# TensorE turns 384 scores of the first half in three pieces of 128, and VectorE sums the other 64

## The chip, the cores and the metric
One NeuronCore of a Trainium2 chip runs the kernel. The metric is the device time of one execution in microseconds, the median of several runs. The profile is of one further execution.

## The reference
The input has 16 sequences of 512 tokens of 128 numbers. Each layer-normalised token goes to two branches, which are added to the token:

```python
q, k, v = (xn @ w + b for w, b in projections)      # 16 heads of 8
scores = einsum('bhsd,bhskd->bhsk', q, k_win) * SCALE   # window of 7 neighbours
attn = softmax(where(valid, scores, -inf))
attention = einsum('bhsk,bhskd->bhsd', attn, v_win) @ w_o + b_o
h = gelu(einsum('nd,erd->enr', xn, W1))             # 8 experts, rank 64
experts = top-2 of (2 * einsum('enr,edr->ned', h, W2)), weighted by a softmax of the gates
out = x + attention + experts
```

A score is a sum of 8 products (one head). All is float32.

## The kernel before
The 8192 tokens lie 64 to a partition, in order. They are worked in `GROUPS` = 8 groups of 8 positions (`GROUP`); a group of 8 x 128 tokens is worked in two halves of `HALF` = 4 positions. The loop over t = 0 to 7 is written out in full, and each engine has its own program of it; semaphores tie them. Pass t does the attention of group t, the hidden layer of the experts for group t + 1, the projections for t + 2 and the normalisation for t + 3.

For half h of group t:

- VectorE (`products`, L748) multiplies q, from the bank `qbank[h]`, with the 7 neighbouring k into `prod[h]`: 7 x 512 = 3584 numbers per partition. Seen as scores, these are `HALF * WH` = 448 groups (`WH` = 7 x 16 = 112) of 8 products each.
- The sums over 8 are made in two ways. Half 1: VectorE reduces all 448 (`scores`, L757). Half 0: TensorE (`scores_T`, L980) takes for each of the 4 positions 8 transposing matmuls of 112 columns, eight elements apart, that accumulate into `chain[0]`: 112 rows of 128 columns, the summed scores turned. ScalarE copies them into `scT` (L577), and TensorE turns them back with 4 transposes into `qbank[0]` (`scores`, L988).
- VectorE takes maximum (L776) and subtracts it (L782), half 0 and then half 1; ScalarE takes the exponential (L559); VectorE sums (L790) and inverts (L794); GpSimd multiplies (L413, `probabilities`).
- VectorE weights v with them into `prod[h]` again (L802); TensorE sums over the window by transposing matmuls (`attention_out`, L1056, 28 for a half) and projects (`project_out`, L1064).

VectorE's order in a pass: first products, the low parts of `x_hi`/`x_lo` for t + 2 (L683), second products, reduce of half 1, the maxima and subtractions, the sums, statistics for t + 4 (L665), weighting of half 0, the choice of experts for t + 2 (12 small operations), weighting of half 1. The products of a half wait until TensorE has read the weighted ones of the pass before out of the same `prod`. For t = 7 the weighting is cut into 4 parts per half.

TensorE's order in a pass: `attention_out` of half 1 of t - 1, `project_out` of half 0, `scores_T`, `project_out` of half 1, `scores`, `gates_T` of t + 1 (L1037), projections for t + 2 (L939), expert products (L1002), hidden layer (L1024), `attention_out` of half 0, the rest of the hidden layer, transposes for t + 3 (L922).

GpSimd multiplies the gates into `hid` (L424), makes the gates from the choice (L389, L405), and adds the results. The gates go to DRAM and come back spread over partitions (`spread_gates`). ScalarE evicts the projections (L519 and next) between the exponentials.

Of the kernel before, what the change touches and what calls it, by code (L numbers as in the profile page):

```python
# [6 lines left out]
BATCH, SEQ, DIM = 16, 512, 128  # L7
HEADS, HEAD_DIM = 16, 8
WINDOW, REACH = 7, 3
# [4 lines left out]
P = 128  # L14
# [11 lines left out]
HALF = GROUP // 2  # L26
# [7 lines left out]
HD = HALF * DIM  # L34
WH = WINDOW * HEADS
HW = HALF * HEADS
CHUNKS = EXPERTS * RANK // P
PER_CHUNK = P // RANK
GW = GROUP * EXPERTS
# [38 lines left out]
def active(n):  # L78

    return not isinstance(n, int) or 0 <= n < GROUPS  # L80
# [7 lines left out]
def attention_and_experts(nc, x, w_proj, b_proj, bv, wo, bo, w1, w2, const, out):  # L88
    f32, f32r = mybir.dt.float32, mybir.dt.float32r
    ALU, ACT, AX = mybir.AluOpType, mybir.ActivationFunctionType, mybir.AxisListType.X  # L90
# [4 lines left out]
    with ExitStack() as ctx:  # L95
        def sb(name, shape, dt=f32):
            return ctx.enter_context(nc.sbuf_tensor(name, shape, dt))
# [4 lines left out]
        def sem(name):  # L102
            return ctx.enter_context(nc.semaphore(name))
# [8 lines left out]
        wp_hi, wp_lo = (sb(f"wp_{x}", [P, W_ALL], f32r) for x in ("hi", "lo"))  # L112
        w1_hi, w1_lo = (sb(f"w1_{x}", [P, CHUNKS * P], f32r) for x in ("hi", "lo"))
        w_out = sb("w_out", [P, DIM])
        w2_sb = sb("w2_sb", [P, CHUNKS, DIM])
        bias_r = sb("bias_r", [P, B_ALL], f32r)
# [13 lines left out]
        prod = [sb(f"prod{h}", [P, WINDOW, HD]) for h in range(2)]  # L130
        sc = [sb(f"sc{h}", [P, HW, WINDOW]) for h in range(2)]
        smax = [sb(f"smax{h}", [P, HW]) for h in range(2)]
        srec = [sb(f"srec{h}", [P, HW]) for h in range(2)]
        ssum = [sb(f"ssum{h}", [P, HW]) for h in range(2)]
        scT = sb("scT", [P, HD])
        oT_sb = [sb(f"oT_sb{h}", [P, HD]) for h in range(2)]
        y_sb = oT_sb
        hid = sb("hid", [P, 2 * CHUNKS, HD])
# [41 lines left out]
        qbank = [pb("qbank0"), pb("qbank1")]  # L180
        chain = [pb("chain0"), pb("chain1")]
# [7 lines left out]
        ident = const_sb[:, C_IDENT:C_IDENT + P]  # L189
# [48 lines left out]
        s_scT = sem("s_scT")  # L238
        s_scT_sb = sem("s_scT_sb")
        s_score = [sem("s_score0"), sem("s_score1")]  # L240
        s_mask = sem("s_mask")
        s_max = sem("s_max")
        s_dif = sem("s_dif")
# [20 lines left out]
        def spread(a, *dims):  # L264

            return bass.AP(a.tensor, a.offset, [list(a.ap[0]), *map(list, dims)])
# [61 lines left out]
        def _(pool):  # L328
# [81 lines left out]
            def probabilities(t, h):  # L410

                pool.wait_ge(s_rec, 2 * t + h + 1)
                nc.gpsimd.tensor_tensor(sc[h][:], sc[h][:],  # L413
                                        spread(srec[h][:, 0:1], [1, HW], [0, WINDOW]),
                                        ALU.mult).then_inc(s_prob, 1)
# [40 lines left out]
        def _(act):  # L456
# [117 lines left out]

            def scores_in(t):
                act.wait_ge(s_scT, t + 1)
                act.activation(scT[0:WH, :], chain[0][0:WH, :], ACT.Copy).then_inc(s_scT_sb, 1)  # L577

            def halo_end_in():

# [73 lines left out]
        def _(dve):  # L654
# [99 lines left out]
            def scores(t):  # L754

                dve.wait_ge(s_qk, 2 * t + 2)
                nc.vector.tensor_reduce(qbank[1][:, 0:HALF * WH],  # L757
                                        spread(prod[1][:, 0, 0:1], [HEAD_DIM, HALF * WH], [1, HEAD_DIM]),
                                        AX, ALU.add).then_inc(s_score[1], 1)

            def maximum(t, h):
                dve.wait_ge(s_score[h], t + 1)
                s = qbank[h][:, 0:HALF * WH]
                masks = []
                if isinstance(t, int) and t == 0 and h == 0:
                    masks = [(j, 0, REACH - j, 0) for j in range(REACH)]
                if not active(t + 1) and h == 1:
                    masks = [(HALF - 1 - i, WINDOW - REACH + i, WINDOW, 1) for i in range(REACH)]
                for i, (j, a, b, side) in enumerate(masks):
                    part = s[:, j * WH + a * HEADS:j * WH + b * HEADS]  # L770
                    ins = nc.vector.tensor_scalar(part, part, edge[side], None, ALU.add)
                    if i == len(masks) - 1:
                        ins.then_inc(s_mask, 1)
                        dve.wait_ge(s_mask, side + 1)

                nc.vector.tensor_reduce(  # L776
                    spread(smax[h][:, 0:1], [HEADS, HALF], [1, HEADS]),
                    spread(s, [WH, HALF], [1, HEADS], [HEADS, WINDOW]), AX, ALU.max).then_inc(s_max, 1)
# [43 lines left out]
            def body(t, odd):  # L822
                if active(t) and past(t, 1):
                    products(t, 0)
                if active(t + 2) and past(t, 1):
                    low_part(t + 2, odd)
                if active(t):
                    if past(t, 1):
                        products(t, 1)
                        scores(t)  # L830
                    for h in range(2):
                        maximum(t, h)
                        less_maximum(t, h)
                    if not past(t, 1):
                        choose(1)
                    for h in range(2):
                        total(t, h)
                        inverse(t, h)
                if active(t + 4):
                    statistics(t + 4)  # L840
                if active(t):
                    weighted(t, 0, parts=1 if active(t + 1) else LAST_PARTS)
                if active(t + 2):
                    choose(t + 2)
                if active(t):
                    weighted(t, 1, parts=1 if active(t + 1) else LAST_PARTS)
# [17 lines left out]
            for j in range(HALO):  # L864
                last = nc.vector.bn_stats(halo_rows[0][:, j, :], XH[:, j, :])
# [46 lines left out]
        def _(pe):  # L912
# [55 lines left out]
            def scores_T(t):  # L968


                pe.wait_ge(s_qk, 2 * t + 1)
                if past(t, 1):
                    pe.wait_ge(s_oT_sb, 2 * t - 1)
                else:
                    pe.wait_ge(s_gT_sb, 1)
                for j in range(HALF):
                    for d in range(HEAD_DIM):
                        p = bass.AP(prod[0][:].tensor, j * WINDOW * DIM + d,
                                    [list(prod[0][:].ap[0]), [HEAD_DIM, WH]])
                        last = nc.tensor.matmul(chain[0][0:WH, j * P:(j + 1) * P], p, ident,  # L980
                                                is_transpose=True, start=d == 0, stop=d == HEAD_DIM - 1)
                last.then_inc(s_scT, 1)

            def scores(t):

                pe.wait_ge(s_scT_sb, t + 1)
                for j in range(HALF):
                    last = nc.tensor.transpose(qbank[0][:, j * WH:(j + 1) * WH],  # L988
                                               scT[0:WH, j * P:(j + 1) * P], ident[0:WH, 0:WH])
                last.then_inc(s_score[0], 1)  # L990

            def experts_out(t, h):
# [171 lines left out]
```

## Time and profile before

| | us |
|---|---|
| median of 3 runs (lowest, highest) | 294.89 (294.69, 295.21) |
| the profiled execution | 293.56 |
| its span, from the first to the last instruction | 291.8 |
| PE / PEld busy | 270.4 / 253.8 |
| DVE busy | 255.9 |
| POOL busy | 211.3 |
| ACT busy | 175.6 |

PE is TensorE's matmuls, PEld its loads of the stationary operand, which overlap them, DVE is VectorE, ACT ScalarE, POOL GpSimd. Busy times are of the whole span; which engine another waits for changes from the start through the middle to the end, so they say only where to look.

### The profile page before, as it was taken

The page shows a single profiled execution, that of the slowest core. Times are in us where ns is not written, and L with a number is a line of the kernel's source. Part 1 is how long each engine was busy: PE and PEld are TensorE (multiplying, and loading weights), DVE is VectorE, ACT ScalarE, POOL GpSimd, SP SyncE. Part 2 cuts the span into 40 slices and gives each one's busy share as a digit, 9 for nine tenths or more (in the row PEclk, how much of TensorE's full clock was granted, in tenths as well). Part 3 has the DMA queues.
Part 4 walks back from the last instruction along what each step waited for, and adds up shares of the span by engine and source line. Part 5 has one row for each costly group of instructions (what it writes and reads, how often), then busy time and mean ns, then how long its engine had stood idle before and what let it go on. Part 6 is the DMA issues. An engine that isn't in the chain of part 4 may idle for free.

```text
span 291.8 us, 5357 instructions
## 1 busy us (share of the span) xinstructions
PE 270.4 (93%) x1992; PEld 253.8 (87%) x1992; DVE 255.9 (88%) x341; ACT 175.6 (60%) x431; POOL 211.3 (72%) x246
## 2 busy tenths in 40 slices
PE   2979888997879999999999999999999999999985
PEld 2877678986769989998899889998999899999975
DVE  3867699989997999998899989997999789999993
ACT  1088973993629854894749763985576463844300
POOL 2864427889699999779995999566877689739510
PEclk9979999999999999999999999999999999999979
DMA  6644229001910590158002940257015600590102
GB/s 197 210 136 136 93 73 216 5 0 47 218 32 1 166 201 0 51 147 171 0 1 81 200 88 0 79 124 163 3 73 150 145 2 0 133 224 12 72 0 75
DMA packets 13542, 27.18 MB, mean 93 GB/s; under 512 B 1230, under 2 KB 3020, under 8 KB 13516
## 3 DMA queue, kind: packets, MB, share of 16 engines
q1 hardware_dynamic: 12108, 25.82, 35.1%
q10 hardware_dynamic: 1408, 1.01, 1.2%
q8 instruction: 16, 0.26, 0.4%
q14 instruction: 10, 0.08, 0.1%
HBM read 22.37 MB, written 4.46 MB: 92 GB/s over the span
## 4 chain that ended last, share of the span: by engine, by line
PE 70%; DMA 10%; DVE 9%; POOL 4%; ACT 3%; issue 2%; SPq 1%; POOLq 0%; ACTq 0%
PE ybank L1002 16%; PE chain L1056 15%; PE front L1024 10%; PE front L939 7%; DMA spread_gates<-gates_dram 7%; PE chain L980 6%; PE ybank L1064 4%; PE chain L1024 3%; POOL hid L424 3%; PE chain L939 3%; PE front L922 2%; DMA prod<-in_x_dram 2%; PE front L936 2%; DVE prod L748 1%; DVE qbank L757 1%
## 5 line engine op out<-in xcount | busy, mean ns | idle before, releaser
L424 POOL TENSOR_TENSOR hid<-hid,spread_gates 128x512 f32<-128x512 f32 x64 | 84.7, 1356 | 18.2 <-DMA spread_gates<-gates_dram 15.5
L748 DVE TENSOR_TENSOR prod<-qbank,KV 128x3584 f32<-128x3584 f32 x16 | 62.2, 3889 | 10.0 <-PE chain L1056 7.6
L802 DVE TENSOR_TENSOR prod<-sc,KV 128x3584 f32<-128x3584 f32 (+1 forms) x22 | 63.9, 2929 | 1.6 <-POOL sc L413 1.6
L1002 PEld LDWEIGHTS ybank<-w_sb,hid 128*128 128x128 f32 x512 | 59.7, 192 | 0.7
L1002 PE MATMUL ybank<-w_sb,hid 128*128 128x128 f32 x512 | 59.7, 275 | 0.0
L1056 PE MATMUL chain<-const_sb,prod 128*128 128x128 f32 x448 | 53.3, 278 | 4.2 <-DVE prod L802 4.2
L1056 PEld LDWEIGHTS chain<-const_sb,prod 128*128 128x128 f32 x448 | 51.1, 144 | 6.2 <-DVE prod L802 2.2
L413 POOL TENSOR_TENSOR sc<-sc,srec 128x448 f32<-128x448 f32 x16 | 26.9, 1686 | 17.5 <-DVE srec L794 17.5
L535 ACT ACTIVATE hid<-front 128x512 f32<-128x512 f32 x48 | 28.5, 598 | 11.7 <-PE front L1024 8.1
L567 ACT ACTIVATE oT_sb<-chain 128x512 f32<-128x512 f32 x16 | 9.6, 598 | 40.4 <-PE chain L1056 40.4
L757 DVE TENSOR_REDUCE qbank<-prod 128x448 f32<-128x3584 f32 x8 | 31.1, 3894 | 0.2
L339 POOL TENSOR_TENSOR group_mean<-group_st 128x8 f32<-128x8 f32 x8 | 16.0, 2006 | 19.4 <-DVE group_st L665 19.3
L980 PE MATMUL chain<-const_sb,prod 128*112 128x128 f32 x256 | 29.3, 273 | 0.0
L980 PEld LDWEIGHTS chain<-const_sb,prod 128*112 128x112 f32 x256 | 28.5, 174 | 0.0
L519 ACT ACTIVATE KV<-front 128x256 f32<-128x256 f32 x48 | 19.7, 410 | 6.7 <-PE front L939 5.7
L1024 PE MATMUL front<-x_hi,w_lo 128*128 128x512 f32 x48 | 20.2, 421 | 0.1
L559 ACT ACTIVATE sc<-qbank 128x448 f32<-128x448 f32 x16 | 16.5, 1034 | 5.2 <-DVE qbank L782 5.1
L1024 PE MATMUL front<-x_hi,w_hi 128*128 128x512 f32 x48 | 19.0, 395 | 0.0
L1024 PE MATMUL front<-x_lo,w_hi 128*128 128x512 f32 x48 | 18.9, 394 | 0.0
L577 ACT ACTIVATE scT<-chain 112x512 f32<-112x512 f32 x8 | 4.8, 598 | 23.2 <-PE chain L980 23.2
L339 POOL TENSOR_TENSOR group_rstd<-group_rstd,const_sb 128x8 f32<-128x8 f32 x24 | 16.8, 699 | 1.9
L380 POOL TENSOR_TENSOR X<-X,oT_sb 128x512 f32<-128x512 f32 x14 | 17.7, 1288 | 0.0
(148 smaller groups left out, 569.4 us busy)
## 6 DMA issues: line engine op xcount, KB each, us to landing
spread_gates<-gates_dram SPq DMA_DIRECT2D x32, 512.0 KB, 8.6
X<-in_x_dram SPq DMA_DIRECT2D x8, 512.0 KB, 3.6
out_dram<-X SPq DMA_DIRECT2D x7, 512.0 KB, 2.8
out_dram<-X SPq DMA_DIRECT2D x2, 256.0 KB, 2.1
prod<-in_x_dram SPq DMA_DIRECT2D x2, 168.0 KB, 4.6
prod<-in_w_dram ACTq DMA_DIRECT2D x1, 256.0 KB, 5.5
w_sb<-in_w_dram ACTq DMA_DIRECT2D x1, 256.0 KB, 6.1
gates_dram<-gT SPq DMA_DIRECT2D x8, 32.0 KB, 2.5
```

Of the source, the lines that this page charges most:

```text
L339: nc.gpsimd.tensor_tensor(out, in0, in1, alu).then_inc(done, 1)
L413: nc.gpsimd.tensor_tensor(sc[h][:], sc[h][:], spread(srec[h][:, 0:1], [1, HW], [0, WINDOW]), ALU.mult).then_inc(s_prob, 1)
L424: nc.gpsimd.tensor_tensor(hid[:, i, :], hid[:, i, :], spread_gates[:, m, h * HD:(h + 1) * HD], ALU.mult).then_inc(s_hidg, 1)
L535: act.activation(hid[:, i, :], rounds[i % 3][:], ACT.Gelu).then_inc(s_hid, 1)
L748: nc.vector.tensor_tensor(spread(prod[h][:, 0, 0:1], [DIM, WINDOW], [WINDOW * DIM, HALF], [1, DIM]), spread(qbank[h][:, 0:1], [0, WINDOW], ...
L757: nc.vector.tensor_reduce(qbank[1][:, 0:HALF * WH], spread(prod[1][:, 0, 0:1], [HEAD_DIM, HALF * WH], [1, HEAD_DIM]), AX, ALU.add).then_in ...
L802: last = nc.vector.tensor_tensor(spread(prod[h][:, 0, first * DIM:first * DIM + 1], [HD, WINDOW], [HEAD_DIM, pairs], [1, HEAD_DIM]), sprea ...
L939: last = nc.tensor.matmul(bank[:, 0:width], a, b[:, 0:width], start=False, stop=i == 2, skip_group_check=True)
L980: last = nc.tensor.matmul(chain[0][0:WH, j * P:(j + 1) * P], p, ident, is_transpose=True, start=d == 0, stop=d == HEAD_DIM - 1)
L1002: last = nc.tensor.matmul(ybank[h][:, j * DIM:(j + 1) * DIM], hid[:, h * CHUNKS + m, j * P:(j + 1) * P], w2_sb[:, m, :], start=False, stop ...
L1024: last = nc.tensor.matmul(rounds[i % 3][:], a[:, m * P:(m + 1) * P], c[:, h * HALF:(h + 1) * HALF, :], start=a is w1_lo, stop=a is w1_hi a ...
L1056: last = nc.tensor.matmul(chain[h][:, j * P:(j + 1) * P], prod[h][:, k, j * DIM:(j + 1) * DIM], ident, is_transpose=True, start=k == 0, st ...
```

## The change
For half 0 the 448 scores are no longer cut by position (4 x 112) but in full pieces of 128 columns: three pieces (`TURNED` = 3) make 384 scores, by 24 transposing matmuls instead of 32, a copy of 128 x 384 instead of 112 x 512, and 3 transposes back instead of 4. The last 64 scores (`TAIL`) are reduced by VectorE into the same bank, in a new step `scores_left` between the reduce of half 1 and the first maximum. It waits until TensorE has written its part (`s_score[0]`); the first maximum waits for it (`s_score_left`).

```diff
+TURNED = 3
+TAIL = HALF * WH - TURNED * P
...
-        scT = sb("scT", [P, HD])
+        scT = sb("scT", [P, TURNED * P])
...
-                act.activation(scT[0:WH, :], chain[0][0:WH, :], ACT.Copy).then_inc(s_scT_sb, 1)
+                act.activation(scT[:], chain[0][:, 0:TURNED * P], ACT.Copy).then_inc(s_scT_sb, 1)
...
+            def scores_left(t):
+
+                dve.wait_ge(s_score[0], t + 1)
+                nc.vector.tensor_reduce(qbank[0][:, TURNED * P:HALF * WH],
+                                        spread(prod[0][:, TURNED * P * HEAD_DIM // HD, TURNED * P * HEAD_DIM % HD:],
+                                               [HEAD_DIM, TAIL], [1, HEAD_DIM]),
+                                        AX, ALU.add).then_inc(s_score_left, 1)
+
             def maximum(t, h):
-                dve.wait_ge(s_score[h], t + 1)
+                if h == 0:
+                    dve.wait_ge(s_score_left, t + 1)
+                else:
+                    dve.wait_ge(s_score[1], t + 1)
...
                         scores(t)
+                    scores_left(t)
                     for h in range(2):
...
-                for j in range(HALF):
+                for c in range(TURNED):
                     for d in range(HEAD_DIM):
-                        p = bass.AP(prod[0][:].tensor, j * WINDOW * DIM + d,
-                                    [list(prod[0][:].ap[0]), [HEAD_DIM, WH]])
-                        last = nc.tensor.matmul(chain[0][0:WH, j * P:(j + 1) * P], p, ident,
+                        p = bass.AP(prod[0][:].tensor, c * P * HEAD_DIM + d,
+                                    [list(prod[0][:].ap[0]), [HEAD_DIM, P]])
+                        last = nc.tensor.matmul(chain[0][:, c * P:(c + 1) * P], p, ident,
                                                 is_transpose=True, start=d == 0, stop=d == HEAD_DIM - 1)
...
-                for j in range(HALF):
-                    last = nc.tensor.transpose(qbank[0][:, j * WH:(j + 1) * WH],
-                                               scT[0:WH, j * P:(j + 1) * P], ident[0:WH, 0:WH])
+                for c in range(TURNED):
+                    last = nc.tensor.transpose(qbank[0][:, c * P:(c + 1) * P], scT[:, c * P:(c + 1) * P], ident)
```

VectorE's order in pass t = 3 stood thus, from the second products (L748) to the sums:

```order
L748 TENSOR_TENSOR prod<-qbank,KV 128x7x4x128
L757 TENSOR_REDUCE qbank<-prod 128x448
L776 TENSOR_REDUCE smax<-qbank 128x64
L782 TENSOR_TENSOR qbank<-qbank,smax 128x448
L776 TENSOR_REDUCE smax<-qbank 128x64
```

and stands now (the lines are those of the changed kernel, L751 is the products, L760 the reduce of half 1):

```order
L751 TENSOR_TENSOR prod<-qbank,KV 128x7x4x128
L760 TENSOR_REDUCE qbank<-prod 128x448
L767 TENSOR_REDUCE qbank<-prod 128x64
L790 TENSOR_REDUCE smax<-qbank 128x64
L796 TENSOR_TENSOR qbank<-qbank,smax 128x448
```

One operation more stands ahead of both maxima; nothing else on VectorE is moved.

TensorE's order at the head of a pass, from the weighted values of half 1 to the gates, was

```order
L1056 MATMUL chain<-const_sb,prod 128x128 x28
L1064 MATMUL ybank<-w_out,oT_sb 128x128 x4
L980 MATMUL chain<-const_sb,prod 112x128 x32
L1064 MATMUL ybank<-w_out,oT_sb 128x128 x4
L988 MATMUL qbank<-const_sb,scT 128x112 x4
L1037 MATMUL chain<-const_sb,gates 128x128
```

and is

```order
L1070 MATMUL chain<-const_sb,prod 128x128 x28
L1078 MATMUL ybank<-w_out,oT_sb 128x128 x4
L995 MATMUL chain<-const_sb,prod 128x128 x24
L1078 MATMUL ybank<-w_out,oT_sb 128x128 x4
L1003 MATMUL qbank<-const_sb,scT 128x128 x3
L1051 MATMUL chain<-const_sb,gates 128x128
```

The places are the same; only the two groups of turned scores are fewer and wider.

## Rows read from the trace of the kernel before
**Rows 1.** The page: the chain that ended last, share of the span by engine.
```profile
PE 70%; DMA 10%; DVE 9%; POOL 4%; ACT 3%; issue 2%; SPq 1%; POOLq 0%; ACTq 0%
```

**Rows 2.** Two stretches: us, busy us of PE, PEld, DVE, ACT, POOL, PEclk, DMA share, GB/s.
```profile
112.90:144.60 31.70, 31.62 (x241) 29.89 (x241) 29.31 (x35) 22.13 (x55) 27.26 (x30) 1.00 0.36 85
208.00:238.30 30.30, 30.30 (x233) 29.07 (x232) 26.98 (x25) 18.13 (x45) 23.25 (x17) 1.00 0.36 89
```

**Rows 3.** TensorE lines L980, L988 (duration ns min/median/max) and the page on L1056.
```profile
L980 PEld LDWEIGHTS chain<-const_sb,prod x256: 172/174/176, 44.7 to 267.4; 128*112 128x112 f32 x128
L980 PE MATMUL chain<-const_sb,prod x256: 272/273/273, 44.8 to 267.5; 128*112 128x128 f32 x128
...
L988 PE MATMUL qbank<-const_sb,scT x32: 259/259/286, 49.2 to 268.8; 112*128 112x112 f32 x32
...
L1056 PEld LDWEIGHTS chain<-const_sb,prod 128*128 128x128 f32 x448 | 51.1, 144 | 6.2 <-DVE prod L802 2.2
```

**Rows 4.** Timeline (start us, us), TensorE and ScalarE, 141 to 150 us.
```profile
141.36 3.22 PE L1056 MATMUL chain<-const_sb,prod 128*128 128x128 f32 x28
...
145.31 3.66 PE L980 MATMUL chain<-const_sb,prod 128*112 128x128 f32 x32
...
148.81 1.06 PE L1064 MATMUL ybank<-w_out,oT_sb 128*128 128x128 f32 x8
149.01 0.60 ACT L577 ACTIVATE scT<-chain 112x512 f32<-112x512 f32 x1 [2.89 <-PE chain L980]
...
149.70 0.56 PE L988 MATMUL qbank<-const_sb,scT 112*128 112x112 f32 x4
```

**Rows 5.** Timeline, VectorE and one row of ScalarE, 144 to 180 us; idle before in brackets.
```profile
144.62 3.89 DVE L748 TENSOR_TENSOR prod<-qbank,KV 128x3584 f32<-128x3584 f32 x1 [0.43 <-PE chain L1056]
...
148.55 3.90 DVE L757 TENSOR_REDUCE qbank<-prod 128x448 f32<-128x3584 f32 x1
...
152.35 0.61 DVE L776 TENSOR_REDUCE smax<-qbank 128x64 f32<-128x448 f32 x1
...
153.00 0.63 DVE L782 TENSOR_TENSOR qbank<-qbank,smax 128x448 f32<-128x448 f32 x1
...
154.19 1.04 ACT L559 ACTIVATE sc<-qbank 128x448 f32<-128x448 f32 x1
...
155.26 0.62 DVE L790 TENSOR_REDUCE ssum<-sc 128x64 f32<-128x448 f32 x1 [0.44 <-ACT sc L559]
...
170.52 3.89 DVE L748 TENSOR_TENSOR prod<-qbank,KV 128x3584 f32<-128x3584 f32 x1 [0.67 <-PE chain L1056]
174.60 1.29 DVE L683 TENSOR_TENSOR x_lo<-front,x_hi 128x512 fp32r<-128x512 f32 x2 [0.19 <-ACT x_hi L491]
176.31 3.89 DVE L748 TENSOR_TENSOR prod<-qbank,KV 128x3584 f32<-128x3584 f32 x1 [0.43 <-PE chain L1056]
```

**Rows 6.** Timeline of the seventh pass (t = 6): GpSimd, TensorE, VectorE.
```profile
250.89 4.57 POOL L413 TENSOR_TENSOR sc<-sc,srec 128x448 f32<-128x448 f32 x1 [0.19 <-DVE srec L794]
...
260.18 3.22 PE L1056 MATMUL chain<-const_sb,prod 128*128 128x128 f32 x28
...
255.50 3.89 DVE L802 TENSOR_TENSOR prod<-sc,KV 128x3584 f32<-128x3584 f32 x1 [0.87 <-POOL sc L413]
259.31 3.88 DVE L748 TENSOR_TENSOR prod<-qbank,KV 128x3584 f32<-128x3584 f32 x1
263.49 3.89 DVE L748 TENSOR_TENSOR prod<-qbank,KV 128x3584 f32<-128x3584 f32 x1 [0.30 <-issue]
```

**Rows 7.** Timeline, TensorE: its wait at the start of the steady part.
```profile
86.65 0.33 PE L1037 MATMUL chain<-const_sb,gates 128*128 128x128 f32 x1 [2.02 <-POOL gates L405]
```

**Rows 8.** The end (t = 7): VectorE and TensorE rows, and one stretch as in rows 2.
```profile
276.49 8.88 DVE L802 TENSOR_TENSOR prod<-sc,KV 128x896 f32<-128x896 f32 x8
...
279.42 7.23 PE L1056 MATMUL chain<-const_sb,prod 128*128 128x128 f32 x49 [0.79 <-DVE prod L802]
...
280.00:283.00 3.00, 3.00 (x16) 3.00 (x16) 3.00 (x4) 0.00 (x0) 0.00 (x0) 0.50 0.00 0
```

More of the change, by code:

```diff
@@ L240, in attention_and_experts @@
         s_score = [sem("s_score0"), sem("s_score1")]
+        s_score_left = sem("s_score_left")
         s_mask = sem("s_mask")
```

## The prediction
> **What bounds the kernel now.** I read the page's chain first: of the chain that ended last, 70% is TensorE's work, 10% transfers, 9% VectorE's [rows 1]. So the next question is where TensorE is that chain, and where it isn't. The busy times by stretch answer it for the middle: between two starts of the second products, 112.90 and 144.60 us, TensorE is busy 31.62 of 31.70 us, at the full clock, VectorE 29.31; between 208.00 and 238.30 TensorE is busy all the time [rows 2]. Four such passes lie between the second products of t = 2 (112.9) and of t = 6 (238.3). There TensorE sets the pace, and VectorE waits for it three times a pass: 0.67 us ahead of the first products, 0.19 for the high parts, 0.43 ahead of the second products [rows 5]. It is close behind: 1.29 us of waits at the joints, and 0.44 in the softmax for ScalarE's exponential.
>
> The steady part begins where TensorE has waited 2.02 us for GpSimd's gates of t = 2 and goes on at 86.65 [rows 7]. The scores of t = 0 and t = 1 lie ahead of that point. The last part, from the second products of t = 7 at 263.49 on, is VectorE's: reduce, softmax, weighting, to the last product [rows 6, 8].
>
> **What TensorE is spared.** The 32 transposing matmuls of L980 take 3.66 us in one pass, and one of them lasts 0.273, so they start every (3.66 - 0.273) / 31 = 0.109 us [rows 3, 4]. Eight fewer save 0.87 us, if the wider ones start as often. The 4 transposes back take 0.56 with one at 0.259, a step of 0.100; three at 0.109 take 0.07 less. Together 0.94 us a pass.
>
> Whether the wider ones start as often isn't shown: each now loads 128 columns, eight elements apart, where it loaded 112. The nearest row is L1056, which loads 128 columns side by side: 28 of 0.278 in 3.22 us, also 0.109 [rows 4]. So neither the width nor the spacing alone shows in the step; both stream 128 columns of the identity, and I take that to be what paces them: 0.109. The load alone lasts 174 ns at 112 spaced columns, 144 at 128 adjoining ones [rows 3]. The worse bounds: the step grows by 128/112 to 0.125, so 24 take 3.00 instead of 3.50 and the pass saves 0.57; or the step becomes the whole load, 174 x 128/112 = 199 ns (a rival below). Below 0.109 the two rows leave no reason to go.
> The Trainium skill (TensorE: Matmul & The Clock Gate, LDWEIGHTS (loading the stationary operand)) has the load's time rise with the number of columns. It speaks against the width: by it the load grows by a seventh, and if loads set the step the pass saves 0.57 and not 0.94. The equal steps of the 112 and the 128 column rows speak for the load lying hidden [rows 4].
>
> ScalarE's copy of the turned scores (0.60 us) falls between the two halves of this work, and the output projection (1.06 from 148.81) covers it [rows 4]. 384 columns instead of 512 can only shorten it; I cost it at nothing. Without that cover it would cost its 0.6.
>
> **What VectorE gets.** A reduce of 512 products to 64 scores. The reduce of 448 elements takes 0.61 us, that of 3584 takes 3.90 [rows 5]: 1.05 ns per element, so 0.68 for 512. The maximum now waits for its end; such a step from an operation to the one that waits for it is 0.65 from start to start at a duration of 0.61, some 0.04 more [rows 5]. So 0.72 us a pass. From below the bound is 0.61, the 448-element row; from above I allow twice my value, 1.44, for a reason I can't see. It needs TensorE's turned scores to be there: those end at 150.26, the reduce would start at 152.35 [rows 4, 5], so no new wait for TensorE.
>
> Queued behind it on VectorE are both maxima, the subtractions, the sums, then the weighting. In a steady pass most of the 0.72 disappears in the wait for the exponential. Before, the first maximum's subtraction starts at 153.00 and ends at 153.63, the exponential starts only at 154.19, since ScalarE is still evicting projections, and VectorE's first sum starts at 155.26 after a wait of 0.44 [rows 5]. After, the subtraction ends at 154.35 and ScalarE is free earlier, since TensorE's projections come 0.94 earlier; the exponential starts at about 154.38, 0.19 later than now. All behind it is late by about 0.2, not 0.72.
>
> **Does TensorE keep the pace?** VectorE's pass without waits at the joints is 31.70 - 1.29 = 30.41, plus 0.2 is 30.6. TensorE's is 31.70 - 0.94 = 30.76. TensorE still sets it, by a little. Were nothing absorbed, VectorE would take 31.13 and the pass would save 0.57. In the passes t = 4 and 5 VectorE has no statistics of a later group, and there is more room. Four passes: -3.78 us.
>
> **Passes t = 0 and 1: nothing.** The saving lies ahead of the 2.02 us wait [rows 7] and makes that wait longer. VectorE's 0.72 twice is cut to some 0.2 at the same wait for ScalarE, and then to nothing by the wait for TensorE ahead of the next first products, 0.67 in the pass shown [rows 5].
>
> **Pass t = 6: a loss.** There are no projections to evict, so nothing absorbs the 0.72. GpSimd's probabilities wait for VectorE's reciprocal, take 4.57 us beside VectorE's weighting, and VectorE waits 0.87 for them and begins the second weighting at 255.50; the first products of t = 7 follow at 259.31 and end at 263.19; the second start at 263.49, after TensorE [rows 6]. With all of it 0.72 later VectorE is free at about 263.84 on this pass's own scale, and TensorE no longer decides (its transposes started at 260.18, now just after the weighting's end). The pass is 0.35 longer instead of 0.94 shorter.
>
> **The end, t = 7: a loss.** From the second products on the chain is VectorE's up to the last weighting (eight parts, 8.88 us) and TensorE behind it [rows 8]. Plus 0.72.
>
> **Sum.** -3.78 + 0.35 + 0.72 = -2.7 us. The profiled execution is 293.56 us (span 291.8), so 290.9 for it. The median of the three runs is 294.89, 1.3 above it; I take the difference over: 294.89 - 2.7 = **292.2 us**. About 0.2%, 0.6 us, is what a measurement here can tell from no change.
>
> **Rivals.**
> The width sets the step (0.125): 4 x -0.57 + 0.35 + 0.72 = -1.2, 293.7 us. For it: a spaced load of 112 columns is already longer than an adjoining one of 128. Against: the equal steps [rows 3, 4]. Chance 0.13.
>
> TensorE's clock at the end. Now the granted clock is 0.50, its lower level of 1.2 GHz, from 280 to 283, after TensorE had stood idle beside the last weighting; 49 transposes take 7.23 us, where 0.109 each makes 5.5 with the last one's length [rows 8, 4]. TensorE will end its expert products 0.94 earlier and be asked for the transposes 1.07 later, so it idles 2 us longer. If the low clock lasts to the end, the last transposes and the output projection are late by 1 to 2 us: about -1.2, 293.7 us. Against: VectorE paces these parts at 1.11 us each, and seven transposes at the low clock (16 in 3 us) take 1.3. It may also come earlier and cost less. Chance 0.12.
>
> VectorE's addition costs twice what I take, 1.44. Then passes t = 2 and 3 save only some 0.4 each by its pace, t = 4 and 5 still 0.94, t = 6 loses 1.07 and the end 1.44: -0.2, 294.7 us. Chance 0.10.
>
> Slower: the step of the wider, spaced transposes is their whole load, 199 ns. Then 24 take 4.78 where 32 take 3.50, +1.28 - 0.07 = +1.2 a pass, five passes of TensorE and 0.72 at the end: +6.8, 301.7 us. It decides from a step of 137 ns on, where 3.56 - 24 x 0.137 is no more than the quarter of 1.07 that four passes must earn. For it speaks only the 174 ns row; at 112 columns such loads overlap [rows 3, 4]. Chance 0.08.
>
> Better than forecast: t = 6 keeps its pace, since GpSimd's probabilities slip in ahead of VectorE's weighting and don't take 4.57 us: -4.0, 290.9 us. Chance 0.07.
>
> **Numbers.** The forecast has 0.50, its own range -3.4 to -2.1 (291.5 to 292.8). The range of 290.8 to 294.3 adds the better case, the step by width and the clock, and leaves out about 0.18: the slow case and the double cost. Faster by over 0.2%: 0.80 (forecast, width, clock nearly whole, better). Within: 0.12. Slower: 0.08.
>
> **What would show it.** The turned scores take 24 x 0.109, about 2.78 us with the last one's length, in place of 3.66; the added reduce 0.68; the passes between second products 30.8 for t = 3 and 4 instead of 31.7, TensorE without gaps; the waits of 0.44 gone and VectorE's wait ahead of the first products near nothing; t = 6 about 25.5 from second products to second products, where it is 25.2 (238.3 to 263.49) [rows 2, 6]; the end 0.7 longer. A step above 0.12 in the timeline, gaps in TensorE in the steady passes, or a low clock through the last 16 products would make the prediction wrong.

## The result and the profile after

The changed kernel takes 291.26 us in the median of 4 runs (290.95 to 291.98), the kernel before, with one run more, 295.05 in the median of 4 (294.69 to 295.92). The ratio is 0.987, interval 0.984 to 0.990: 3.8 us, 1.3% faster. Once more beside the kernel before, it was again 0.987 (0.981 to 0.993). The forecast was 292.2 us, 0.9% faster. Ratios, and the spread of the kernel before that is given below, are of fast runs alone: those less than 1.5% above the fastest of the same kernel.

The profiled execution is 290.95 us with a span of 289.1, against 293.56 and 291.8: 2.6 us less. That this equals the forecast sum is partly chance, as shown below: one term is missing from it, and the two profiled executions began differently.

The page of the changed kernel, the chain that ended last and the groups of the turned scores:

```profile
PE 71%; DVE 13%; DMA 6%; ACT 4%; POOL 3%; issue 2%; SPq 1%; POOLq 0%; DVEq 0%; ACTq 0%
...
L995 PE MATMUL chain<-const_sb,prod 128*128 128x128 f32 x192 | 22.7, 275 | 0.0
L995 PEld LDWEIGHTS chain<-const_sb,prod 128*128 128x128 f32 x192 | 22.0, 192 | 0.0
```

TensorE is still the chain's largest part. Its loads for the turned scores now last 192 ns, where they lasted 174 [rows 3]. The steady passes t = 2, 3 and 4, from second products to second products, and the shorter t = 5 (us, busy us of PE, PEld, DVE, ACT, POOL, clock, DMA):

```profile
112.87:143.71 30.84, 30.77 (x232) 29.02 (x231) 29.73 (x36) 22.10 (x55) 27.03 (x29) 1.00 0.37 87
143.71:174.53 30.82, 30.75 (x232) 29.00 (x231) 29.72 (x36) 22.10 (x55) 27.25 (x29) 1.00 0.38 88
174.53:205.35 30.82, 30.75 (x232) 29.00 (x231) 28.87 (x28) 22.10 (x55) 24.57 (x22) 1.00 0.33 87
205.35:234.83 29.48, 29.48 (x224) 28.23 (x223) 27.59 (x27) 18.07 (x46) 23.31 (x15) 1.00 0.41 91
```

They take 30.84, 30.82, 30.82 and 29.48 us, where it was 31.7 three times and 30.3 [rows 2]. TensorE has 0.07 us of gaps in each of the first three, about as before (0.08). VectorE's busy time rose by 0.4 and ends 1.1 below the pass. How VectorE stands in the second of them (start, length, idle before in brackets):

```profile
143.71 3.89 DVE L751 TENSOR_TENSOR prod<-qbank,KV 128x3584 f32<-128x3584 f32 x1 [0.43 <-PE chain L1070]
147.64 3.90 DVE L760 TENSOR_REDUCE qbank<-prod 128x448 f32<-128x3584 f32 x1
151.44 0.68 DVE L767 TENSOR_REDUCE qbank<-prod 128x64 f32<-128x512 f32 x1
152.16 0.62 DVE L790 TENSOR_REDUCE smax<-qbank 128x64 f32<-128x448 f32 x1
...
154.55 0.61 DVE L804 TENSOR_REDUCE ssum<-sc 128x64 f32<-128x448 f32 x1
...
169.06 3.88 DVE L751 TENSOR_TENSOR prod<-qbank,KV 128x3584 f32<-128x3584 f32 x1
172.86 1.28 DVE L686 TENSOR_TENSOR x_lo<-front,x_hi 128x512 fp32r<-128x512 f32 x2
174.53 3.89 DVE L751 TENSOR_TENSOR prod<-qbank,KV 128x3584 f32<-128x3584 f32 x1 [0.39 <-PE chain L1070]
```

and the chain's pieces (start, length, what) at its head:

```profile
143.68 0.89 PE ybank L1078 x8
144.57 2.67 PE chain L995 x24
```

The 24 turned matmuls take 2.67 us, where the 32 took 3.49 in the same chain before. The added reduce takes 0.68 and the maximum follows 0.72 after its start. The sums at 154.55 follow without a wait, where they had one of 0.44. They start 10.84 us after the second products, where it was 10.64 [rows 5]: 0.20 later and not 0.72, as forecast. Of VectorE's three waits at the joints [rows 5] only the last is left, 0.39 to 0.43.

In the seventh pass and at the end VectorE decides (GpSimd, then VectorE):

```profile
248.11 4.57 POOL L416 TENSOR_TENSOR sc<-sc,srec 128x448 f32<-128x448 f32 x1 [0.19 <-DVE srec L808]
...
234.83 3.89 DVE L751 TENSOR_TENSOR prod<-qbank,KV 128x3584 f32<-128x3584 f32 x1 [0.57 <-PE chain L1070]
...
252.71 3.89 DVE L816 TENSOR_TENSOR prod<-sc,KV 128x3584 f32<-128x3584 f32 x1 [0.87 <-POOL sc L416]
256.52 7.68 DVE L751 TENSOR_TENSOR prod<-qbank,KV 128x3584 f32<-128x3584 f32 x2
```

The two products of t = 7 run together from 256.52 on with no wait between. The second start about 3.80 us after the first, as the first do after the weighting (252.71 to 256.52), so at about 260.32: 25.49 us after 234.83, where it was 25.14 (238.35 to 263.49). From there to the span's end it is 28.8 us, where it was 28.3.

### The profile page after: what moved, and what is told of

Read it like the earlier page. It is cut to its first block, busy times and chain, and to the rows that moved or that the text cites. A ratio compares the mean times of both kernels' runs of the same rounds, so it can differ in the third digit from the quotient of the medians.

```text
span 289.1 us, 5221 instructions
## 1 busy us (share of the span) xinstructions
PE 263.8 (91%) x1920; PEld 246.4 (85%) x1920; DVE 259.8 (90%) x349; ACT 174.8 (60%) x431; POOL 213.6 (74%) x246
## 4 chain that ended last, share of the span: by engine, by line
PE 71%; DVE 13%; DMA 6%; ACT 4%; POOL 3%; issue 2%; SPq 1%; POOLq 0%; DVEq 0%; ACTq 0%
PE chain L1070 15%; PE ybank L1016 15%; PE front L1038 10%; PE front L954 9%; PE chain L995 5%; PE chain L954 3%; PE chain L1038 3%; PE ybank L1078 3%; DVE prod L751 3%; DVE qbank L760 3%; DMA spread_gates<-gates_dram 3%; PE front L937 2%; PE front L951 2%; DMA prod<-in_x_dram 2%; POOL hid L427 1%
## 5 line engine op out<-in xcount | busy, mean ns | idle before, releaser
L427 POOL TENSOR_TENSOR hid<-hid,spread_gates 128x512 f32<-128x512 f32 x64 | 86.4, 1385 | 14.3 <-DMA spread_gates<-gates_dram 14.3
L751 DVE TENSOR_TENSOR prod<-qbank,KV 128x3584 f32<-128x3584 f32 x16 | 62.1, 3887 | 5.7 <-PE chain L1070 3.5
L1070 PE MATMUL chain<-const_sb,prod 128*128 128x128 f32 x448 | 53.2, 278 | 7.2 <-DVE prod L816 7.1
L1070 PEld LDWEIGHTS chain<-const_sb,prod 128*128 128x128 f32 x448 | 50.8, 143 | 9.7 <-issue 4.3
L538 ACT ACTIVATE hid<-front 128x512 f32<-128x512 f32 x48 | 28.3, 598 | 7.4 <-PE front L1038 3.8
L760 DVE TENSOR_REDUCE qbank<-prod 128x448 f32<-128x3584 f32 x8 | 31.1, 3893 | 0.2
L995 PE MATMUL chain<-const_sb,prod 128*128 128x128 f32 x192 | 22.7, 275 | 0.0
L995 PEld LDWEIGHTS chain<-const_sb,prod 128*128 128x128 f32 x192 | 22.0, 192 | 0.0
L951 PE MATMUL front<-bias_r,ones_r 128*128 128x264 f32 x48 | 14.6, 305 | 3.0 <-DVE prod L894 1.7
```

The lines of the kernel that those rows point to most:

```text
L427: nc.gpsimd.tensor_tensor(hid[:, i, :], hid[:, i, :], spread_gates[:, m, h * HD:(h + 1) * HD], ALU.mult).then_inc(s_hidg, 1)
L538: act.activation(hid[:, i, :], rounds[i % 3][:], ACT.Gelu).then_inc(s_hid, 1)
L751: nc.vector.tensor_tensor(spread(prod[h][:, 0, 0:1], [DIM, WINDOW], [WINDOW * DIM, HALF], [1, DIM]), spread(qbank[h][:, 0:1], [0, WINDOW], ...
L760: nc.vector.tensor_reduce(qbank[1][:, 0:HALF * WH], spread(prod[1][:, 0, 0:1], [HEAD_DIM, HALF * WH], [1, HEAD_DIM]), AX, ALU.add).then_in ...
L995: last = nc.tensor.matmul(chain[0][:, c * P:(c + 1) * P], p, ident, is_transpose=True, start=d == 0, stop=d == HEAD_DIM - 1)
L1070: last = nc.tensor.matmul(chain[h][:, j * P:(j + 1) * P], prod[h][:, k, j * DIM:(j + 1) * DIM], ident, is_transpose=True, start=k == 0, st ...
```

## The experiments

Durations of a pass are read between the starts of second products in each profile. "The end" is from those of t = 7 to the span's end. The changed kernel and the version with the last two passes as before were run twice. All but the run of adjoining columns, a single execution, were timed beside the kernel before, and the ratio is to that.

| | t = 2, 3, 4 | t = 5 | t = 6 | end | ratio to before |
|---|---|---|---|---|---|
| before | 31.69, 31.69, 31.70 | 30.34 | 25.14 | 28.31 | |
| changed | 30.84, 30.82, 30.82 | 29.48 | 25.49 | 28.78 | 0.987 (0.984 to 0.990) |
| changed, again | 30.82, 30.83, 30.83 | 29.48 | 25.49 | 29.10 | 0.987 (0.981 to 0.993) |
| turned alone | 30.81, 30.82, 30.82 | 29.47 | 24.76 | 28.17 | 0.982 (0.977 to 0.987) |
| left alone | 31.69, 31.69, 31.70 | 30.34 | 25.49 | 28.89 | 1.002 (0.999 to 1.006) |
| last two as before | 30.83, 30.82, 30.83 | 29.48 | 25.14 | 28.04 | 0.986 (0.981 to 0.990) |
| last two as before, again | 30.83, 30.82, 30.83 | 29.48 | 25.13 | 28.00 | 0.984 (0.978 to 0.990) |
| left twice | 31.07, 31.03, 31.05 | 29.48 | 26.22 | 29.53 | 0.999 (0.995 to 1.002) |
| t = 0 alone | 31.69, 31.69, 31.70 | 30.36 | 25.15 | 28.01 | 0.995 (0.991 to 0.998) |
| t = 1 alone | 31.70, 31.69, 31.69 | 30.37 | 25.15 | 28.30 | 1.000 (0.996 to 1.004) |
| adjoining | 30.74, 30.76, 30.76 | 29.41 | 25.48 | 28.96 | one execution |
| two pieces | 31.41, 31.40, 31.40 | 29.15 | 26.55 | 30.02 | 1.001 (0.997 to 1.006) |
| by pass | 30.82, 30.83, 30.83 | 29.16 | 25.37 | 28.09 | 0.986 (0.980 to 0.992) |

The end differs by itself: in six executions of five kernels whose last two passes are those of the kernel before it is 28.00 to 28.31.

### TensorE's part alone
```diff
                     if past(t, 1):
                         products(t, 1)
                         scores(t)
-                    scores_left(t)
...
             def maximum(t, h):
-                if h == 0:
-                    dve.wait_ge(s_score_left, t + 1)
-                else:
-                    dve.wait_ge(s_score[1], t + 1)
+                dve.wait_ge(s_score[h], t + 1)
```


> The changed kernel without VectorE's added reduce: the last 64 scores of half 0 are left unsummed, everything else is as changed. Theory (TensorE sets four passes and VectorE the last two): the passes from second products to second products stay at 30.83 us for t = 2 to 5, t = 6 goes to about 24.8 (VectorE free at once instead of 25.5), the end is 0.5 to 0.7 shorter than in the changed kernel: in all 1.2 us faster than the changed kernel, 3.8 us of profile faster than before. Rival (VectorE pays the 0.72 in each of eight passes): 4 to 5.8 us faster than the changed kernel.

This kernel leaves the last 64 scores of half 0 unsummed. The steady passes move by 0.03 at most; t = 6 falls from 25.49 to 24.76 and the end from 28.78 to 28.17, 1.3 together. The passes came out as the theory had them; the rival is out. Timed, it is 0.982 of before, and the changed kernel 0.987; the two intervals overlap, so the difference rests on the profiles. In t = 6 TensorE's saving alone is worth 0.38 (25.14 to 24.76).

### VectorE's part alone
```diff
 (to the kernel before)
+            def scores_left(t):
+                dve.wait_ge(s_score[0], t + 1)
+                nc.vector.tensor_reduce(qbank[0][:, TURNED * P:HALF * WH], ...).then_inc(s_score_left, 1)
...
             def maximum(t, h):
-                dve.wait_ge(s_score[h], t + 1)
+                if h == 0:
+                    dve.wait_ge(s_score_left, t + 1)
+                else:
+                    dve.wait_ge(s_score[1], t + 1)
...
                         scores(t)
+                    scores_left(t)
```


> The kernel before with the added reduce of 64 scores as well (TensorE turns all 448 as before, VectorE writes the last 64 once more over them). Theory: the steady passes stay at 31.70 us, since the added 0.72 goes into the wait for the exponential and the waits for TensorE; t = 6 goes from 25.2 to about 25.5 and the end is 0.5 to 0.7 longer: +1.0 us, +0.3%. Rival (VectorE pays in each pass): +4 us or more.

The same from the other side: 31.69 to 31.70 as before, t = 6 0.35 longer, the end 0.58. The measured 1.002 doesn't exclude no change (interval 0.999 to 1.006), but excludes 4 us. Where the 0.72 goes in a steady pass shows on VectorE's own rows of this kernel:

```profile
145.89 3.89 DVE L751 TENSOR_TENSOR prod<-qbank,KV 128x3584 f32<-128x3584 f32 x1 [0.43 <-PE chain L1071]
149.81 3.90 DVE L760 TENSOR_REDUCE qbank<-prod 128x448 f32<-128x3584 f32 x1
153.62 0.68 DVE L767 TENSOR_REDUCE qbank<-prod 128x64 f32<-128x512 f32 x1
154.34 0.62 DVE L790 TENSOR_REDUCE smax<-qbank 128x64 f32<-128x448 f32 x1
...
171.79 3.89 DVE L751 TENSOR_TENSOR prod<-qbank,KV 128x3584 f32<-128x3584 f32 x1 [0.49 <-PE chain L1071]
...
177.58 3.89 DVE L751 TENSOR_TENSOR prod<-qbank,KV 128x3584 f32<-128x3584 f32 x1 [0.43 <-PE chain L1071]
```

The added reduce stands there, and the pass behind it is as long as without it. The wait ahead of the first products is 0.49, where it was 0.67 [rows 5]: 0.18 of the 0.72 came as far as that.

### The last two passes as before
```diff
+LAST_TURNED = GROUPS - 3
...
-                    scores_left(t)
+                    if t <= LAST_TURNED:
+                        scores_left(t)
 (and the forms of 4 x 112 in scores_T, scores_in and scores for t above it)
```


> The changed kernel, but passes t = 6 and 7, where VectorE decides, turn their scores in four pieces of 112 as before and have no added reduce. Theory: t = 2 to 5 stay at 30.83, t = 6 comes back to 25.2 and the end loses its 0.5 to 0.7: 0.8 to 1.1 us faster than the changed kernel, about 4.6 of the median below before, if the median of the changed kernel is 3.8 below. Rival (TensorE sets the end too): no faster than the changed kernel, or slower.

And the second time:

> The same as the run with the last two passes as before, once more beside the changed kernel. Theory: 0.35 in t = 6 and 0.5 to 0.7 at the end below the changed kernel, 0.9 to 1.1 us. Rival: the difference seen in the first run was the start's clock alone.

Both profiles have it: t = 6 at 25.14 and 25.13, the end at 28.04 and 28.00, against 25.49 and 28.78 in the changed kernel and 25.49 and 29.10 in its second run. The median was 290.18 the first time. The second time, on one chip with the changed kernel (290.67), it was 289.31, with ratios to before of 0.984 (0.978 to 0.990) and 0.987 (0.981 to 0.993). So by place in the profile it is 1.1 to 1.5 us better, and the medians go the same way by 1.4; the intervals of the ratios are wider than that.

### The added reduce made twice
```diff
                 dve.wait_ge(s_score[0], t + 1)
-                nc.vector.tensor_reduce(qbank[0][:, TURNED * P:HALF * WH], ...).then_inc(s_score_left, 1)
+                for i in range(2):
+                    nc.vector.tensor_reduce(qbank[0][:, TURNED * P:HALF * WH], ...).then_inc(s_score_left, 1)
+                    if i == 0:
+                        dve.wait_ge(s_score_left, 2 * t + 1)
...
-                    dve.wait_ge(s_score_left, t + 1)
+                    dve.wait_ge(s_score_left, 2 * (t + 1))
```


> The changed kernel with VectorE's added reduce made twice, one after the other: +0.72 us more of VectorE's time a pass. Theory: VectorE has some 0.4 us left in t = 2 and 3 and over 1.2 in t = 4 and 5, so t = 2 and 3 grow by 0.3 each to about 31.15, t = 4 and 5 stay at 30.8, t = 6 and the end grow by 0.7 each: 2.2 us slower than the changed kernel. Rival (VectorE has no room at all since the change): +0.72 in each of six passes, 4.3 us slower. Rival (VectorE has room everywhere): 1.4 us slower.

t = 6 and the end are 0.73 and 0.75 longer, as expected, and t = 5 is as long. But t = 2, 3 and 4 all take 31.03 to 31.07. The pieces add to 2.2 us, as expected, which is partly luck: t = 2 and 3 lost less, and t = 4 lost what it was not to. The expectation of 30.8 for t = 4 failed: VectorE waits there for TensorE again ahead of both products (0.17 and 0.43 at 201.47 and 207.27), and yet the pass is longer. What holds TensorE is read in its order of t = 4 (TensorE with its load, then ScalarE):

```profile
195.65 0.40 PE L1041 MATMUL chain<-x_hi,w_hi 128*128 128x512 f32 x1
196.02 0.19 PEld L1041 LDWEIGHTS front<-x_hi,w_lo 128*128 128x128 f32 x1 [0.41 <-ACT hid L538]
196.02 0.50 PE L1041 MATMUL front<-x_hi,w_lo 128*128 128x512 f32 x1
...
186.72 0.99 ACT L562 ACTIVATE sc<-qbank 128x448 f32<-128x448 f32 x1 [1.70 <-DVE qbank L799]
...
190.84 3.22 ACT L477 ACTIVATE xn<-X,group_shift,group_rstd 128x128 f32<-128x128 f32 x8
194.08 1.28 ACT L538 ACT_TABLE_LOAD   x1
195.37 1.09 ACT L538 ACTIVATE hid<-front 128x512 f32<-128x512 f32 x2
```

A hidden-layer matmul starts at 196.02, where the step of the ones about it is 0.23 and it would have been about 195.88. Its load waited for ScalarE's eviction of `hid` (195.37 on), which frees the bank. The chain's piece with it takes 1.64 us against 1.40, and the pass is 0.23 longer than in the changed kernel. In t = 3 the piece takes 1.61, and the pass is 0.21 longer. ScalarE had waited 1.70 for VectorE's subtraction, and all that it does in between, normalisation and table load too, follows late. The same exponential in the changed kernel waited 0.96 and nothing came of it:

```profile
184.30 1.01 ACT L562 ACTIVATE sc<-qbank 128x448 f32<-128x448 f32 x1 [0.96 <-DVE qbank L796]
...
193.00 1.29 ACT L538 ACTIVATE hid<-front 128x512 f32<-128x512 f32 x2
```

So VectorE's delay reaches TensorE by way of ScalarE, before any of TensorE's transposes has to wait for VectorE. This is read from these rows; no run changes ScalarE's order.

### The change in t = 0 alone, and in t = 1 alone
```diff
-LAST_TURNED = GROUPS - 3
+TURNED_IN = (0,)        (and (1,) in the other)
...
-                if t <= LAST_TURNED:
+                if t in TURNED_IN:
```


> The kernel before, with the change in pass t = 0 alone. New theory: TensorE's scores of t = 0 lie on the way to the gates of t = 1, so the time between the first and the second write of the gates to DRAM falls from 30.2 to 30.5 us (before, and e2) to 29.2 to 29.7 (as in the four kernels that have the change), and the kernel is 0.9 us faster than before, -0.3%; from the second products of t = 2 on it is as before. Rival, the prediction's step: what is saved there makes only the wait for GpSimd's gates longer, no difference to before.

> The kernel before, with the change in pass t = 1 alone. Theory: TensorE's wait for GpSimd's gates of t = 2 grows from 2.0 to about 2.9 us and swallows it, and VectorE's 0.72 is swallowed by the waits behind: the distance from the second write of the gates to the second products of t = 2 stays at 45 us, no difference to before beyond 0.2 us. Rival: t = 1 saves as t = 0 and t = 2 do, -0.9 us.

The first run has the change in t = 0 alone, the second in t = 1 alone. The two writes of the gates to DRAM (SyncE's queue), in the kernel before:

```profile
37.45 0.54 SPq L298 DMA_DIRECT2D gates_dram<-gT  x1
...
67.97 0.48 SPq L298 DMA_DIRECT2D gates_dram<-gT  x1
```

with t = 0 alone:

```profile
35.98 0.54 SPq L303 DMA_DIRECT2D gates_dram<-gT  x1
...
65.42 0.48 SPq L303 DMA_DIRECT2D gates_dram<-gT  x1
```

and with t = 1 alone:

```profile
39.01 0.54 SPq L303 DMA_DIRECT2D gates_dram<-gT  x1
...
69.57 0.48 SPq L303 DMA_DIRECT2D gates_dram<-gT  x1
```

The way between them is 30.52, 29.44 and 30.56 us. It is 30.23 with VectorE's part alone, and 29.22 to 29.73 in the ten profiles of kernels that have the change in t = 0. So t = 0 saves about 1.0 us by the means of the two sorts (30.44 and 29.43), and timed it gives 0.995 (0.991 to 0.998), 1.6 us with an interval from 0.5 to 2.6.

Not all of it has to be TensorE's. In the kernel before, the chain doesn't lead over the scores of t = 0 but over the transfer of the gates and GpSimd's multiplication (first two rows). With VectorE's part alone that transfer landed sooner, and the chain leads over the 32 turned scores. With t = 0 alone it leads over the 24. The third and the fourth row are of these two kernels:

```profile
41.30 12.37 DMA spread_gates<-gates_dram
53.80 5.07 POOL hid L424 x4
...
46.45 3.51 PE chain L995 x32
...
43.48 2.68 PE chain L1002 x24
```

Where the chain leads over TensorE's scores the way is 30.23 with 32 of them and 29.22 to 29.50 with 24 (six profiles), about 0.9 less. Where it leads over the transfer it is 30.52 and 30.56 in the two kernels without the change in t = 0, and 29.38 to 29.73 in four with it. GpSimd had to wait for the transfer's second half in the three kernels without the change in t = 0, and in none of the ten profiles with it; no run shows why.

t = 1 gives nothing: ratio 1.000, and from the second write to the second products of t = 2 it stays 45.0. TensorE's wait for the gates of t = 2 took it in:

```profile
88.32 0.33 PE L1070 MATMUL chain<-const_sb,gates 128*128 128x128 f32 x1 [2.96 <-POOL gates L410]
```

2.96 us instead of 2.02 [rows 7].

### Adjoining columns
```diff
-                        p = bass.AP(prod[0][:].tensor, c * P * HEAD_DIM + d,
-                                    [list(prod[0][:].ap[0]), [HEAD_DIM, P]])
+                        p = bass.AP(prod[0][:].tensor, c * P * HEAD_DIM + d * P,
+                                    [list(prod[0][:].ap[0]), [1, P]])
```


> The changed kernel, but each transposing matmul of the scores loads 128 adjoining columns instead of 128 that lie eight apart; the 384 sums are then over the wrong products and the output is not the reference's. Theory (the spacing makes the load longer, and a load of 193 ns is the 0.002 us by which the step of 0.111 exceeds 0.109): loads of 144 ns as in the weighted values' transposes, a step of 0.109, 24 in 2.62 instead of 2.67 us, 0.05 us a pass. Rival (128 columns make the step of 0.111, whatever their spacing): 0.111 as in the changed kernel.

Line L995 of this kernel, its loads and matmuls, and its piece of the chain in t = 3:

```profile
L995 PEld LDWEIGHTS chain<-const_sb,prod x192: 139/141/144, 42.9 to 260.4; 128*128 128x128 f32 x192
L995 PE MATMUL chain<-const_sb,prod x192: 272/273/273, 43.1 to 260.5; 128*128 128x128 f32 x192
```

```profile
141.99 2.62 PE chain L995 x24
```

Loads of 141 ns, 24 matmuls in 2.62 us, and passes 0.06 to 0.10 shorter. So at the same 128 columns the spacing makes the load longer, 193 against 141 ns, and very little of it comes through.

### Two pieces
```diff
-TURNED = 3
+TURNED = 2
```


> The changed kernel with TensorE turning two pieces (256 scores) and VectorE reducing 192: 1.79 us of VectorE in place of 0.72, 8 matmuls fewer again. Theory from the run with the reduce made twice (VectorE's delay reaches TensorE by ScalarE's exponential and its evictions of the hidden layer, each pass t = 2 to 4 at 31.05 with 1.44 us): t = 2 to 4 take 31.4 us, t = 6 and the end 1.07 longer each than in the changed kernel, t = 0 and t = 5 some 0.8 shorter: 1.4 to 2.5 us slower than the changed kernel. Rival (TensorE's saving still counts): 30.0 us a pass, 1.5 us faster than the changed kernel.

t = 2 to 4 take 31.40 to 31.41, t = 6 and the end 1.06 and 1.24 more than in the changed kernel. The ratio to before is 1.001 (0.997 to 1.006): the whole gain is gone.

The 31.4 came as expected, but ScalarE's route is the reason in t = 4 alone. There TensorE waits 1.33 us for the eviction of `hid`:

```profile
196.12 0.50 PE L1038 MATMUL front<-x_hi,w_lo 128*128 128x512 f32 x1 [1.33 <-ACT hid L538]
```

In t = 3 the chain leads over VectorE's operations from joint to joint, and over ScalarE's exponential between them, but over none of TensorE's: VectorE waits for TensorE ahead of neither product and is busy 30.72 of 31.40 us, TensorE 30.01. In t = 2 it is the same. There VectorE itself is full.

t = 5 is only 0.33 shorter, not 0.8, and t = 0 isn't shorter (29.38), as its chain leads over the transfer. Before the second products of t = 2 there are 2.9 us more, which the expectation had not. Some 1.4 of them are the second transfer of the gates, which took 9.18 us against 7.77 in the changed kernel. The other 1.5 come behind this wait of TensorE, from 85.35 to the second products of t = 2 (27.82 us against 26.29):

```profile
85.35 0.33 PE L1051 MATMUL chain<-const_sb,gates 128*128 128x128 f32 x1 [3.79 <-POOL gates L408]
```

The granted clock was 0.71 from 86 to 88 us, 0.50 (1.2 GHz) from 88 to 90 and 0.94 from 90 to 92. Behind the waits of 2.02 us in the kernel before and of 2.96 with t = 1 alone it stayed at 1.00.

### Pieces chosen by pass
```diff
+PIECES = {0: 3, 2: 3, 3: 3, 4: 3, 5: 2}
+ORDER = sorted(PIECES)
 (four pieces of 112 in the other passes)
```


> Three pieces in the passes t = 0, 2, 3 and 4, two pieces in t = 5 (VectorE sums 192 scores there), four pieces of 112 as before in t = 1, 6 and 7. Theory: as the run with the last two passes as before, but the way from the second products of t = 5 to those of t = 6 falls from 29.48 to about 29.15, as in the run with two pieces: 0.3 us less, 1.3 us below the changed kernel. Rival: VectorE's 1.07 more in t = 5 shows in t = 6, so that 25.14 grows and nothing is won.

For the comparison the changed kernel ran once more:

> The changed kernel itself, once more beside the kernel before, so that the next two are compared with it on one chip. Theory with the pass t = 0 in the sum (0.95 there, 3.46 in t = 2 to 5, less 0.35 in t = 6 and 0.5 to 0.7 at the end): 3.4 to 3.6 us faster than before, -1.2%. The prediction's own sum was -2.7, -0.9%.

t = 5 falls to 29.16 as expected, but t = 6 grows from 25.14 to 25.37, so 0.1 of the 0.3 is left. The median is 289.93 beside 289.31, the ratio 0.986 (0.980 to 0.992): not told apart from the simpler version, which I would keep. The changed kernel's second run (0.987) agrees with the sum that has t = 0 in it.

## Why the prediction was right or wrong

**The pace of the steady part: right.** Four passes gave 0.85, 0.87, 0.88 and 0.86, forecast 0.94 each: 3.46 instead of 3.78. The term "32 at 0.109 to 24 at 0.109" was mis-sized: the wider ones step at 2.67 / 24 = 0.111, so it is 0.82 and not 0.87. The transposes back took 0.49 instead of 0.56, the 0.07 that were forecast.

**The width against the step.** The load grew from 174 to 193 ns, a factor of 1.11. The Trainium skill (TensorE: Matmul & The Clock Gate, LDWEIGHTS (loading the stationary operand)) has the time go by the number of columns; from 112 to 128 that would be 1.14, and the trace agrees roughly on that growth. But with the columns adjoining the load is 141 ns at the same 128, so here the spacing counts for more. The rival in which the width sets the step, 0.125, is out.

**VectorE's reduce: right.** 0.683 us, forecast 0.68, and 0.72 to the next start. It vanishes in the steady passes: with it alone they stay at 31.7. But the room was put too high: I counted VectorE's own waits, and with 1.44 us in place of 0.72 t = 4 grew by 0.23 by way of ScalarE, where the prediction had more room in t = 4 and 5.

**"Passes t = 0 and 1: nothing": wrong for t = 0, right for t = 1.** This is the step that failed. I took all that lies ahead of the 2.02 us wait as saved for nothing. But GpSimd, which makes the gates of t = 2, first multiplies the gates of t = 1 into `hid`, and these come by way of DRAM. What sets off that transfer is TensorE's own turning of the gates of t = 1, which stands behind the scores of t = 0 in its order. A wait ends with what came last, and that had TensorE's earlier work in it. The change in t = 0 alone showed the way shorter by about 1.0 us, and the kernel 0.5% faster (0.2 to 0.9). Of the 1.0 some 0.9 fit TensorE's shorter work, 0.82 of turned scores and the shorter copy (0.50 for 0.60), which it waits for in this pass. In the profiled execution before, the chain of t = 0 leads over a transfer that landed at 53.7, and I read that as the whole story. How often the kernel before is held there by the transfer, and how often by TensorE, stays open.

**t = 6: right,** +0.35 forecast and measured, and the reason as given: alone, VectorE's part gives the same 25.49, and without it t = 6 is at 24.76. The prediction had it 0.94 shorter otherwise; without the reduce it is only 0.38 shorter.

**The end: right in kind,** +0.72 forecast, +0.47 and +0.79 in two profiles of the changed kernel, +0.58 with VectorE's part alone, where the ends of one and the same form lie 0.3 apart. The clock rival: it fell to the lower level of 1.2 GHz again, and TensorE had been idle 2.77 us ahead of it:

```profile
275.18 0.98 PE L1070 MATMUL chain<-const_sb,prod 128*128 128x128 f32 x7 [2.77 <-DVE prod L816]
```

It was low from 277 to 279 and in part of the next two us only (columns as above):

```profile
277.00:279.00 2.00, 2.00 (x10) 2.00 (x11) 2.00 (x3) 0.00 (x0) 0.00 (x0) 0.50 0.00 0
279.00:281.00 2.00, 2.00 (x15) 2.00 (x14) 2.00 (x3) 0.00 (x0) 0.00 (x0) 0.73 0.00 0
281.00:283.00 2.00, 2.00 (x21) 2.00 (x20) 1.92 (x2) 0.60 (x1) 0.00 (x0) 1.00 0.00 0
```

It was back at full before the last transposes, and 49 of them took 7.07 us instead of 7.23, and 7.24 in the second profile. It cost no more than before.

**The sum.** Piece by piece the changed kernel has -1.0 in t = 0, -3.46 in t = 2 to 5, +0.35 and +0.5 to 0.8 at the end: -3.3 to -3.6. The medians say -3.8, with an interval from -4.7 to -2.9. That the forecast of -2.7 came as near as it did is partly luck: t = 0 gave 1.0 that it had not, and the steady passes 0.3 less than it had. The profiled executions differ by 2.6 only, since the changed kernel's own execution reached the first write of the gates 0.89 later (38.34 against 37.45). I took the profile's -2.7 over to the median as it stood; that the two agreed with the profile's difference to 0.1 was no proof of the sum.

Still open is how much of the last 0.3 us between pieces and medians is real; the runs of the kernel before spread from 291.5 to 296.4.

## What to carry to other kernels

Before writing off a saving because a wait for another engine or a transfer follows, follow that wait back past the transfer to what issued it: if your engine's own work stands there, the saving counts. Work moved to a second engine is free only as far as that engine's waits reach, and the limit may come through a third engine (here ScalarE, between 0.72 and 1.44 us of added work), before the second engine is full. Where passes are bound by different engines, make the split by pass.

## What the runs showed of the hardware

The start differs from execution to execution, and TensorE's clock with it. From 12 to 26 us the mean granted clock was 1.00, 0.88 or 0.76 in the thirteen profiled executions, and the first write of the gates came at 35.7 to 36.0 us with 1.00 (four), at 37.2 to 38.3 with 0.88 (six), and at 38.9 to 39.0 with 0.76 (three). Two of them:

```profile
12.00:26.00 14.00, 11.81 (x77) 10.49 (x76) 11.30 (x43) 10.09 (x37) 8.41 (x28) 1.00 0.50 151
```

```profile
12.00:26.00 14.00, 9.90 (x49) 9.36 (x49) 10.33 (x39) 8.64 (x33) 8.03 (x25) 0.76 0.49 150
```

No run shows which of the two follows from the other. The 3.3 us between them are nearly what the whole change is worth, so two profiles should be compared by their pieces and not by their spans.
